# Second attention: twelve of thirteen key blocks in high and low parts, in units of three, and the residual's x loaded by SyncE

### Which function is being tuned?

```python
def _L1_xattn_ref(query, key, value, mask, Wq, Wk, Wv, Wo):
    ...
    Q = (query @ Wq).reshape(b, q_len, G, Hpg, dh)
    K = (key @ Wk).reshape(b, kv_len, G, dh)
    V = (value @ Wv).reshape(b, kv_len, G, dh)
    Q = Q / math.sqrt(dh)
    scores = jnp.einsum('bqghd,bkgd->bghqk', Q, K)
    ...
    scores = scores + m * rel[None, None, None]
    scores = jnp.where(mask[:, None, None, None, :], scores, neg)
    w = jax.nn.softmax(scores, axis=-1)
    out = jnp.einsum('bghqk,bkgd->bqghd', w, V)
    out = out.reshape(b, q_len, G * Hpg * dh)
    return out @ Wo
...
x = x + _L1_xattn_ref(_layernorm(x, axis=-1), ctx_2048, ctx_2048, mask_BxS2_bf1, ...)
```

### Which lines change?

Twelve of the thirteen blocks are now split, in four units of three; only the last block is multiplied as plain float32. Of the fourth unit ScalarE makes the high part and VectorE the low part; GpSimd keeps the low parts of the other three. Blocks 9 to 11 move from a buffer that exists twice to one that exists once, under the waits that the other units have. The product's blocks are spaced evenly in TensorE's order (0.83 units each), and some places of GpSimd's and ScalarE's steps move. The copy of x on GpSimd is gone: SyncE loads x a second time, from HBM, for the residual, and the load of the next x waits for the layer norm alone.

```diff
@@ -1037,7 +1037,7 @@
     put("act", -44.2, "queries")
     put("pool", -43.7, "queries")
     put("act", 0, "bias")
-    put("pool", 21, "keep")
+    put("sp", 26, "load_res")
     for g in range(G1):
         at = 26 * (g - 1)
         put("act", at - (10.6 if g else 4.9), "keys", g)
@@ -1045,8 +1045,8 @@
         for i, (kind, j) in enumerate((("kt", 0), ("qt", 0), ("kt", 1), ("kt", 2), ("kt", 3), ("qt", 1))):
             put("pe", at + 0.6 + 1.2 * i, kind, g, j)
             put("act", at + 1.6 + 1.2 * i, kind, g, j)
-    for j in range(4):
-        put("act", (4.8, 6.8, 8.8, 13.4)[j], "values", 0, j)
+    for j in range(PARTS):
+        put("act", 4.4 + 2.5 * j, "values", 0, j)
     put("pool", -24, "values")
     for n in range(pairs):
         at = KT * n
@@ -1059,12 +1059,13 @@
         for c in range(KT):
             put("pe", at + c - LEAD, "columns", n, c)
             put("act", at + c + 0.5, "exp", n, c)
-            put("pe", at + 13.7 + (0.65 * c if c < SPLIT else 0.65 * SPLIT + 1.2 * (c - SPLIT)), "pv", n, c)
+            put("pe", at + 13.7 + 0.83 * c, "pv", n, c)
         put("act", at + 4.2, "high", n, 0)
         put("dve", at + 6.8, "high", n, 1)
         put("dve", at + 9.8, "high", n, 2)
-        for j, low in enumerate((5.7, 8.6, 11.5)):
-            put("pool", at + low, "low", n, j)
+        put("act", at + 13.6, "high", n, 3)
+        for j, low in enumerate((5.7, 8.9, 12.1, 15.3)):
+            put("pool" if j < PARTS - 2 else "dve", at + low, "low", n, j)
         put("act", at + 25.3, "take", n)
     last = KT * pairs
     for j in range(2):
@@ -1077,9 +1078,10 @@
     return {e: [s for _, s in sorted(w, key=lambda x: x[0])] for e, w in work.items()}
 
 
-UNITS = [range(0, 3), range(3, 6), range(6, 9), range(9, 13)]
-SPLIT, WHOLE = 9, 4
-HIGH = {"act": (0,), "dve": (1, 2)}
+UNITS = [range(0, 3), range(3, 6), range(6, 9), range(9, 12), range(12, 13)]
+PARTS = len(UNITS)
+SPLIT = KT - 1
+HIGH = {"act": (0, 3), "dve": (1, 2)}
 
 
 def second_attention(nc, x, out, ctxT, mask, alibi, wq, wkv, wo):
@@ -1093,7 +1095,7 @@
     CHUNK = PAIRS * KT
     ROWSETS = 2 * QT * CHUNKS // 2
     SBANKS, CBANKS = 2, 2
-    C, CP = 1, 8
+    C, CP = 1, 2 * PARTS
 
     with ExitStack() as ctx:
         def sb(name, shape, dt=F32):
@@ -1116,7 +1118,7 @@
         alibi_s = sb("alibi", [P, QT, NH1, 2])
         place = sb("place", [P, KT])
         prob = sb("prob", [P, SPLIT, PAIR])
-        prob_whole = [sb(f"prob_whole{i}", [P, WHOLE, PAIR]) for i in range(2)]
+        prob_whole = [sb(f"prob_whole{i}", [P, PAIR]) for i in range(2)]
         prob_hi, prob_lo = (sb(n, [P, SPLIT, PAIR], F32R) for n in ("prob_hi", "prob_lo"))
         heads, inv = sb("heads", [P, HPG1, S]), sb("inv", [P, HPG1, S])
         inv_rows = sb("inv_rows", [P, 2, PAIR // SQ])
@@ -1133,13 +1135,13 @@
 
         (w_in, al_in, const_set, const_ok, ctx_in, x_in_s, x_kept, mask_in, mask_set, mask_ok, bias_ok, ln_step,
          ln_var, ln_rstd, x_norm, al_step, q_high, q_low, v_high, v_split, k_high, k_low, bank_full, bank_free,
-         rows_full, scored, top_ok, top_in, columns_full, exp_ok, high_act, high_dve, low_ok, pv_done,
+         rows_full, scored, top_ok, top_in, columns_full, exp_ok, high_act, high_dve, low_ok, last_low, pv_done,
          taken, v_ok, spread, inv_ok, gathered, normed, x_done, x_stored, dve_passed, sp_passed, pool_passed) = (
             sem(n) for n in ("w_in", "al_in", "const_set", "const_ok", "ctx_in", "x_in_s", "x_kept", "mask_in",
                              "mask_set", "mask_ok", "bias_ok", "ln_step", "ln_var", "ln_rstd", "x_norm", "al_step",
                              "q_high", "q_low", "v_high", "v_split", "k_high", "k_low", "bank_full", "bank_free",
                              "rows_full", "scored", "top_ok", "top_in", "columns_full", "exp_ok", "high_act",
-                             "high_dve", "low_ok", "pv_done", "taken", "v_ok", "spread", "inv_ok", "gathered", "normed", "x_done",
+                             "high_dve", "low_ok", "last_low", "pv_done", "taken", "v_ok", "spread", "inv_ok", "gathered", "normed", "x_done",
                              "x_stored", "dve_passed", "sp_passed", "pool_passed"))
 
         def f(ap):
@@ -1177,7 +1179,7 @@
 
         def unit_of(c):
 
-            return [u for u in range(4) if c in UNITS[u]][0]
+            return [u for u in range(PARTS) if c in UNITS[u]][0]
 
         def high_of(eng, pair, u):
 
@@ -1207,8 +1209,12 @@
             def batch(part, b, order):
                 for kind, n, j, nxt in order:
                     nb = b + nxt
-                    if kind == "load_x":
-                        sp.wait_ge(x_kept, nb + C)
+                    if kind == "load_res":
+                        sp.wait_ge(x_done, b + C)
+                        stand(sp, sp_passed)
+                        sp.dma_start(x_res[:, :, :], x[b].rearrange("(t p) h -> p t h", p=P)).then_inc(x_kept, 16)
+                    elif kind == "load_x":
+                        sp.wait_ge(x_norm, nb * QT + C)
                         stand(sp, sp_passed)
                         sp.dma_start(x_in[:, :, :], x[nb].rearrange("(t p) h -> p t h", p=P)).then_inc(x_in_s, 16)
                     elif kind == "load_ctx":
@@ -1238,7 +1244,7 @@
 
         @block.gpsimd
         def _(pool):
-            for s in (x_kept, q_low, v_split, k_low):
+            for s in (q_low, v_split, k_low):
                 pool.sem_inc(s, C)
             nc.gpsimd.memset(half[:, :], -0.5).then_inc(const_ok, 1)
             nc.gpsimd.memset(mask8[:, KT - 1:KT], 0).then_inc(mask_set, C)
@@ -1266,16 +1272,12 @@
                 pool.wait_ge(al_step, q + 1)
                 nc.gpsimd.tensor_tensor(lo, alibi_s[:, q, :, :], hi, ALU.subtract).then_inc(const_ok, 1)
             pool.wait_ge(const_ok, 12)
-            pool.sem_inc(low_ok, 3)
+            pool.sem_inc(low_ok, PARTS - 2)
 
             def batch(part, b, order):
                 for kind, n, j, nxt in order:
                     nb = b + nxt
-                    if kind == "keep":
-                        pool.wait_ge(x_done, nb + C)
-                        stand(pool, pool_passed)
-                        nc.gpsimd.tensor_scalar(x_res[:, :, :], x_in[:, :, :], 1.0, None, ALU.mult).then_inc(x_kept, 1)
-                    elif kind == "rstd":
+                    if kind == "rstd":
                         pool.wait_ge(ln_var, nb * QT + QT)
                         nc.gpsimd.tensor_tensor(lnr[:, :], ln2[:, :, 1], half[:, :], ALU.pow).then_inc(ln_rstd, 1)
                     elif kind == "pad":
@@ -1304,7 +1306,7 @@
                                                     k_rows[n % 2][:, :, 0:HD1], ALU.subtract).then_inc(k_low, 1)
                     elif kind == "values":
                         is_free(pool, part, b, ("kv", 0, 3, 1), 1)
-                        pool.wait_ge(v_ok, nb * 4 + C)
+                        pool.wait_ge(v_ok, nb * PARTS + C)
                         stand(pool, pool_passed)
                         for i in range(G1):
                             v = kv_raw[:, :, P // 2 + i * HD1:P // 2 + (i + 1) * HD1]
@@ -1338,7 +1340,7 @@
                     if kind in ("xt", "qp", "kv", "kt", "qt", "wo"):
                         ps = is_free(pe, part, b, step, 0)
                     if kind == "xt":
-                        pe.wait_ge(x_norm, nb * QT + QT)
+                        pe.wait_ge(x_norm, nb * QT + QT + C)
                         for c in range(KC):
                             for q in range(QT):
                                 mm = nc.tensor.transpose(ps[:, c * S + q * P:c * S + (q + 1) * P],
@@ -1398,19 +1400,21 @@
                             pe.wait_ge(taken, nb * PAIRS + n + C)
                         unit = unit_of(j)
                         if j == UNITS[unit][0]:
-                            if unit < 3:
-                                pe.wait_ge(low_ok, (nb * PAIRS + n + 1) * 3 + unit + 1)
+                            if unit < PARTS - 2:
+                                pe.wait_ge(low_ok, (nb * PAIRS + n + 1) * (PARTS - 2) + unit + 1)
+                            elif unit == PARTS - 2:
+                                pe.wait_ge(last_low, nb * PAIRS + n + 1 + C)
                             else:
                                 pe.wait_ge(exp_ok, nb * CHUNK + n * KT + KT + C + CBANKS - 1)
                             if n == 0:
-                                pe.wait_ge(v_ok, nb * 4 + unit + 1 + C)
+                                pe.wait_ge(v_ok, nb * PARTS + unit + 1 + C)
                         first = n // (PAIRS // 2)
                         v = vv[:, j, first:first + G1, :, :].rearrange("p g c d -> p (g c d)")
-                        if unit < 3:
+                        if unit < PARTS - 1:
                             nc.tensor.matmul(ps_o[:, :], v, prob_hi[:, j, :], start=j == 0, stop=False)
```

(29 more changed lines are left out.)

### What does the profiler show before the change?

One profiled execution on the slowest core, in us unless ns is written; L12 is line 12 of the kernel. 1 busy time (PEld: TensorE's weight loads), 2 busy tenths in 40 slices (PEclk: granted clock), 3 DMA queues, 4 the chain that ended last, 5 costly groups with the idle time before them and its releaser, 6 DMA issues. The chain is left out here.

```text
span 4038.7 us, 69540 instructions
## 1 busy us (share of the span) xinstructions
PE 3511.6 (87%) x20492; PEld 3055.5 (76%) x20492; DVE 2785.8 (69%) x4010; ACT 2634.7 (65%) x5371; POOL 2397.1 (59%) x1351
## 2 busy tenths in 40 slices
PE   5999999999999999999857689999999999964994
PEld 4988889988889888899846466666666666644994
DVE  4777777777778677777749577767676677753553
ACT  4777777877777777778622166666666666633772
POOL 1675666666666666666610166757666677636665
PEclk9999999999999999999979789989999999977997
DMA  4655656565565565655520100000000000025663
GB/s 131 171 136 151 164 147 182 132 160 152 140 186 138 156 161 140 179 146 140 140 67 20 36 20 23 0 23 3 20 23 0 22 23 0 3 89 193 224 225 116
DMA packets 296578, 422.17 MB, mean 105 GB/s; under 512 B 102944, under 2 KB 268832, under 8 KB 290720
## 3 DMA queue, kind: packets, MB, share of 16 engines
q1 hardware_dynamic: 252208, 355.33, 32.0%
q10 hardware_dynamic: 40960, 54.56, 5.2%
q0 software_dynamic: 3072, 8.39, 0.6%
HBM read 175.23 MB, written 39.32 MB: 53 GB/s over the span
## 5 line engine op out<-in xcount | busy, mean ns | idle before, releaser
L399 POOL TENSOR_TENSOR a_pt_lo<-a_pt_lo,a_pt_hi 128x768 fp32r<-128x768 f32 (+1 forms) x512 | 1012.8, 2013 | 672.1 <-ACT a_pt_hi L579 672.1
L1322 POOL TENSOR_TENSOR a_prob_lo<-a_prob,a_prob_hi 128x1536 fp32r<-128x1536 f32 x192 | 695.9, 3632 | 350.5 <-ACT a_prob_hi L1511 231.3
L1554 DVE TENSOR_REDUCE a_tops<-a_ps_s 128x1 f32<-128x804 f32 x512 | 500.1, 988 | 326.3 <-PE a_ps_s L1383 323.6
L684 DVE CUSTOM_DVE_ANT_0 a_prob<-a_ps_s,a_mask 128x832 f32<-128x832 f32 x512 | 506.5, 1013 | 92.8 <-PE a_ps_s L414 46.5
L673 DVE STREAM_TRANSPOSE a_prob<-a_prob 128x1664 f32<-128x1664 f32 x256 | 486.0, 1899 | 56.0 <-ACT a_prob L584 35.3
L584 ACT ACTIVATE a_prob<-a_prob,a_negmax 128x1664 f32<-128x1664 f32 x256 | 431.8, 1687 | 113.5 <-DVE a_negmax L691 81.9
L412 PE MATMUL a_ps_o<-a_pt_hi,a_v_hi 128*128 128x256 f32 x1664 | 484.5, 291 | 20.3 <-POOL a_pt_lo L399 19.2
L413 PE MATMUL a_ps_o<-a_pt_hi,a_v_lo 128*128 128x256 f32 x1664 | 472.2, 284 | 0.0
L414 PE MATMUL a_ps_o<-a_pt_lo,a_v_hi 128*128 128x256 f32 x1664 | 469.8, 282 | 0.0
L1392 PE MATMUL a_ps_c<-a_qq,a_kk 69*128 69x512 f32 x832 | 422.9, 520 | 53.4 <-ACT a_prob_whole L1505 39.7
L412 PE MATMUL a_ps_s<-a_k_hi,a_q_hi 128*128 128x416 f32 x1024 | 393.1, 384 | 85.5 <-DVE a_top L684 83.5
(11 more groups left out here) (284 smaller groups left out, 8985.5 us busy)
## 6 DMA issues: line engine op xcount, KB each, us to landing
a_pt_lo<-a_prob SPq DMA_DIRECT2D x1536, 104.0 KB, 3.0
a_pt_lo<-a_prob ACTq DMA_DIRECT2D x512, 104.0 KB, 3.2
f_w_raw<-in_w SPq DMA_DIRECT2D x23, 1536.0 KB, 6.5
f_w_raw<-in_w SPq DMA_DIRECT2D x23, 768.0 KB, 8.3
a_wq_g<-in_wq SPq DMA_DIRECT2D x32, 512.0 KB, 3.7
a_wo_g<-in_wo SPq DMA_DIRECT2D x32, 512.0 KB, 3.8
ctx_own<-in_ctxT SPq DMA_DIRECT2D x8, 1664.0 KB, 8.3
a_ctx_lo<-ctx_own SPq DMA_DIRECT2D x8, 1664.0 KB, 8.8
```

Source lines behind the costliest of these rows:

```text
L399: nc.gpsimd.tensor_tensor(lo, f(lo), f(hi), ALU.subtract).then_inc(pt_low, 1)
L684: nc.vector.tensor_tensor_reduce(prob[head % SIDES][:, q, k].rearrange("p (c k) -> p c k", c=2), ps_s[:, 2 * c:2 * c + 2, 0:CW0], maskt[:, ...
L1322: nc.gpsimd.tensor_tensor(prob_lo[:, k, :], prob[:, k, :], f(prob_hi[:, k, :]), ALU.subtract).then_inc(low_ok, 1)
L1554: nc.vector.tensor_reduce(tops[:, n % 2, j // 2, j % 2:j % 2 + 1], ps_s[:, j % SBANKS, :, 0:CW], AX.XY, ALU.max).then_inc(scored, 1)
```

### How fast was the old version?

| what | before |
|---|---|
| time, median of 3 runs | 4036.36 us (4035.56 to 4055.09) |
| profiled execution: time, span | 4040.59 us, 4038.7 us |
| mean granted TensorE clock | 0.934 |
| busy over the span: TensorE, VectorE, ScalarE, GpSimd | 87%, 69%, 65%, 59% |
| largest wait in the stage, 2700 to 3500 us | VectorE's maxima for TensorE's rows, 191.1 us |
| second largest there | GpSimd's low parts for ScalarE's high part, 132.7 us |

### What was predicted before the run?

The prediction took TensorE to set the pace in the second attention: 73 us saved there less 22 us of added waits gave 51 us net, 4036 - 51 = 3985 us, range 3940 to 4045.

### What happened to the run time?

Run time went up by 1.2%.

The changed kernel takes 4089.64 us (median of 4 runs, 4078.95 to 4098.07) against 4035.96 us before: ratio 1.0121, 95% interval 1.008 to 1.0163. It is slower, by 1.2%, with the whole interval above 1. The profiled execution took 4098.07 us and spans 4096.1 us, at a mean granted TensorE clock of 0.922 (0.934 before).

What follows compares the result with a forecast made beforehand.

Steps and rivals of the forecast that it cites:

- TensorE's saving: Second attention: three float32 key blocks split into high and low parts save TensorE 1.14 us per pair, 73 us over 64 pairs.
- VectorE's load: Second attention: VectorE's added low part takes 2.7 us, raising its work from 14.0 to 16.7 us per pair.
- TensorE's waits: Second attention: VectorE's long operations hold up the maxima; TensorE's waits grow by 0.35 us per pair, 22 us.
- the 1.6 us of idle time per pair: Second attention before the change: TensorE's idle time, said to be mostly where score rows wait for VectorE's maxima.
- The way to the other side: Second attention: VectorE becomes the bound, operations slowed beside GpSimd, 20.6 us per pair, 4105 us; chance of slower 0.16.
- its wait for rows: Second attention, slower case: VectorE still waits 1.2 us per pair for rows, on top of 19.4 us of work.
- The copy of x, which I left out of the sum: GpSimd loses the copy of x; the prediction mentioned this and gave it no size.

### Why was the prediction wrong?

The main cause of the measured outcome: the fourth low part, given to VectorE, reads two operands from SBUF, and such an operation did not run while one of GpSimd's low parts, which also read SBUF, was running; it ended 1.615 us after that had ended. Where the two met, it held VectorE for 3.4 to 4.8 us instead of 1.74 us; the maxima of the score rows stood behind it, and TensorE stood still. With an operation of the same length and place that reads one operand the kernel took 4012.63 us (0.994 of the kernel before, 0.9912 to 0.9968), against 4089.64 us with the change as made (1.0121, 1.008 to 1.0163): 77 us hang on that wait. Only a part of them is the low part's own time. In the stage, from the first pair's result to the last one's, VectorE was busy 67 us less with the one-operand operation: half of that is the low part's own wait, and half is the high parts, which met GpSimd for less time once the low part did not hold them up. The stage was 83 us shorter: TensorE had 36 us less idle time, and 47 us less busy time for as many matmuls, at a granted clock of 0.95 instead of 0.91. The Trainium skill, in "SBUF — State Buffer", section "Who interferes with whom", says the same of the cause: a VectorE instruction with two SBUF inputs contends with a GpSimd instruction that reads SBUF, the later one blocks fully, and a reduction does not contend. This trace agrees, with 1.615 us (1.612 to 1.626) of the high and low parts left after GpSimd's end in every meeting with a low part of GpSimd, and 1.74 us for the reduction beside GpSimd or not.

- **TensorE's saving, forecast at 73 us over 64 pairs: about right in size, but the prediction had no term for a change of the clock.** Splitting three more whole float32 blocks of each pair was to save 1.14 us per pair. In the stage TensorE's busy time fell by 30.4 us only. The trace's records of the clock show 160 us of the stage at the lower of the two levels, 1.2 GHz, before and 239 us after; half of the 79 us more is 39 us of speed lost, so the saving is 30 + 39 = 69 us by this estimate. By the same estimate it is 57 us with the one-operand operation, where 120 us were at the lower level. The loss of 51.9 us in the stage is then 82 us of idle time and 39 us of clock, less 69 us. The lower clock went with more idle time: the four runs of the change had a mean granted clock of 0.922 to 0.926, the runs of the kernel before 0.930 to 0.940. But idle time alone does not set it: two runs of nearly equal idle time (the kernel before, and the kernel before with the second load of x) had 160 and 96 us at the lower level. What the clock adds by itself was not isolated.
- **VectorE's load, forecast at 2.7 us per pair more: right in its sum, by luck.** Its busy time in the stage rose from 873.0 to 1053.2 us, 2.8 us per pair. But busy time in the profile includes the time spent waiting for GpSimd. The new operation has 1.74 us of work and took 2.28 us on average; the rest is the high parts, 0.46 us per pair more, and the scaling of the heads, 0.3 us, which waited longer than before and of which the forecast said nothing (operations that follow at once overlap a little in the profile, so the parts come to some tenths more than the sum).
- **TensorE's waits, forecast to grow by 0.35 us per pair or 22 us: this is the step that failed.** They grew by 82.3 us, 65 us of it matmuls of the score rows that waited for VectorE's maxima and 16 us a new wait for the scaling of the heads. I took 2.7 us, the mean of the high parts, as the length of an operation; it is a mix of 1.75 us alone and up to 4.5 us beside GpSimd before, 4.9 us after. With the one-operand operation in the same place TensorE waited 57 us for the maxima over the stage, against 103 us in the changed kernel. The row to read was the spread, not the mean: the long ones come back from batch to batch at the same pair, so the order in which operations meet decides. In the changed kernel the new low part met GpSimd's low part 15 of 63 times, 13 of them at the same two pairs of a batch. In the pair after the second of these, the second high part took 4.8 us in seven batches of eight; with the one-operand operation it took 2.2 us on average. The scaling of the heads took 3.9 us in 6 of 15 cases instead of 0.67 us. The prediction also read wrongly what the 1.6 us of idle time per pair were: between 2700 and 3500 us TensorE's matmuls waited 20.4 us for the maxima before, and 33.0 us of the 67 us were score columns that waited for ScalarE's exponential.
- **The way to the other side, VectorE slowed beside GpSimd, 4105 us with a chance of 0.16: right in its cause, and near in its time (4089.64 us) partly by luck.** Its form was wrong: VectorE is not full, busy 82% of the stage. Its operations were shorter than the 3.2 to 3.6 us assumed (3.0 us the high parts, 2.3 us the new low part, between 2700 and 3500 us), and its wait for rows, put at 1.2 us per pair without a row that shows it, was 2.7 us (106.4 us in 39 pairs). Its order makes the loss, since what waits there holds up the maxima behind it. An operation of 0.17 us in that place waited up to 6.97 us, and the kernel with it took 4021.12 us, no faster than with the full-length operation that does not wait.
- **The copy of x, which I left out of the sum: no effect found.** The second load in place of the copy, alone, made no difference (0.9997, 0.9975 to 1.0018). In the changed kernel, with the copy put back, the time was 4078.54 us (1.0094, 1.0059 to 1.0128), so there a part of up to about 10 us is not excluded.
- **What stays of the gain without the wait is 24 us, not 73.** With the one-operand operation TensorE was still idle 46 us more than before; the high parts and the scaling of the heads still met GpSimd there (2.70 us and 2.30 us on average between 2700 and 3500 us), and ScalarE's busy time had risen by 80 us over the stage. How the rest divides between these two was not tried.

### What carries over to other kernels?

Before work is moved to VectorE, ask of each of its operations whether it reads two operands from SBUF, and what GpSimd does then: such an operation costs its own time plus what is left of GpSimd's, and the one behind it in VectorE's order pays. A wide gap between the minimum and the maximum of one group of equal shapes (here 1.74 and 4.82 us) was the mark of it here, and the mean hid it. A saving on the engine that sets the pace can be lost whole, as here, when another engine's in-order queue then holds it up.

### What did the runs show of the hardware that was not expected?

A VectorE operation that waits for GpSimd does not always get its turn when GpSimd's operation ends. One of 0.17 us was passed by three more GpSimd operations, back to back, and ended 6.96 us after it began. That happened in two batches; at the same pair of five others, with the same GpSimd operations behind, it ended 0.04 us after the first one (2.44 to 2.48 us). What decides between the two the traces do not show.

The wait goes both ways. GpSimd's low parts, 3.47 us in the median, took up to 5.0 us in the kernel before where they started while VectorE's two-operand operation was running.
